# Four couples of the first pair's expert up-products moved from the third step into the end of the second

## The chip, the cores and the metric

One core of a Trainium2 chip. The metric is the device time of one execution, in microseconds. Its engines run side by side and meet at semaphores: TensorE (matrix products; PE in the profile), VectorE (DVE), ScalarE (ACT), GpSimd (POOL), and SyncE (SP), which here only issues DMAs.

## The reference

A vision transformer's first layer over 64 images of 224 x 224, in float32: 16 x 16 patches are embedded into 256 channels (196 tokens, with a class token 197), then attention with 16 heads and a softmax put together from a cubic, then a mixture of four experts (256 to 1024 to 256), whose outputs are weighted by token with a gate of its own.

```python
h = _L0_tok_ref(x, W, b)                       # patches @ W.T + b + pos
h = concatenate([cls_tok, h], axis=1)
h = h + attn(layernorm(h))                     # stablemax3(q @ k.T), all pairs of tokens
h = h + ffn(layernorm(h))
# ffn: u = sigmoid(x @ Wu + bu); k = clip(ceil(4 u), 1, 4)
#      y_e = relu(x @ W1_e + b1_e) @ W2_e + b2_e
#      out = sum over i of where(k >= i, u / i, 0) * y_(s + i - 1) % 4
```

## The kernel before, in words

The 64 images go in 32 pairs; a tile has 394 columns, two images of 197 tokens. Work is laid out in steps, `step(pair)` for pair from -1 to 33. In a step four stages of four pairs stand side by side: attention of pair b = pair, embedding, projections and score minima of f = pair + 1, the experts of n = pair - 1, and the last sums and the rows of t = pair - 2. The order on each engine is written out by hand: every engine has a function `step`, in which helper functions (each a wait and an instruction or a few) are called one behind the other. `first_step` is step(-1), `second_step` is step(0); from step(1), the "third step", there is one common pattern of 16 slots.

Experts: pair n has 16 **couples** c (four experts of four couples), one in a slot. A couple's ups are seven products of 128 x 197 columns (seven products where eight would be the plain way). `up_half_1(c, ends, begins)` (L1349) has three products that end couple c - 1 and one that begins c; `up_half_2` (L1368) has one that begins c and two that end c - 1. Between them stand, on ScalarE, `up_p1`, `up_v`, `up_x` (L673 to L692, copies out of PSUM with bias) and `relu_1` (L694); on VectorE `up_sums_2` and `up_sums_1` (L1090, L1101); on POOL `relu_2` (L563) and `hidden_sums` (L567, four sums that the downs need). The downs of an expert are seven groups of four products, `product(x, k, ...)` (L1381); `PLACES` (L324) gives the half slot in which each stands: group 0 in half slot 2 of the expert after, group 1 in half slot 3, and so on. Group 0 waits for `r1_ready`, group 1 for `t_ready` of the expert's third couple and, ahead of its last product, of its fourth:

```python
if (k, g_from) == (1, 0):
    pe.wait_ge(t_ready, 4 * last - 1)
...
if (k, c) == (1, last):
    pe.wait_ge(t_ready, 4 * last + 3)
```

`gates(n)` (L582) is one copy and six operations or more on POOL that make the token weights of the experts out of `zb` and `ez`; before, it stands in slot 5 of the step. It waits for `sigmoid` and `sigmoid_2` of VectorE (L1080, L1087: a sum and two reciprocals). The weights are read first in `y_weighted`.

Attention and minima: `gap(b, k)` (L1418) is a product of scores, eight in a step, followed by squares, `poly`, a logarithm and an exponential. `lowest(f, k)` (L1431) and `low(f, k)` (L1047) are the score minima: TensorE multiplies, VectorE reduces 99 x 1576 elements, and the next `lowest` waits for that reduction, since both use the same banks. Minima 4 to 7 stand in slots 12 to 15 of a step, and among them, for pair b, `mean2`, `centre2`, `variance2`, `normal_rows2`, `gate_product`, `gate_sum`, `gate_logit`, `zb_of`, then `q_max_of` (L1055), without which the next step's `gap` doesn't start. `project_out` (L1558) stands ahead of minima 4. In `second_step` of TensorE (L1591) the same work of pairs 0 and 1 stands with no expert work among it, since the third step is the first that has any. Five `embed_product` groups of the pair after next stand there too.

SyncE issues all loads in one queue: for a couple `load_x_part` (L383) and `load_z_part` (L390), each behind a wait for products of the couple before the last, and for an expert `load_a` and `load_s`; also the pixels (`load_x`) and the stores.

Of the kernel before, what the change touches and what calls it, by code (L numbers as in the profile page):

```python
# [15 lines left out]
def vit_block(nc, xT, cls_tok, w_tok, b_tok, pos, w_qk, w_v, w_o, b_o, w1, b1, w2, b2, wu, bu,  # L16
# [22 lines left out]
    E, _, _, F = w1.shape  # L39
# [12 lines left out]
    with ExitStack() as ctx:  # L52
# [3 lines left out]
        def sem(name):  # L56
# [254 lines left out]
        def up_first(c):  # L311
# [53 lines left out]
        def _(sp):  # L365
# [67 lines left out]
            def step(pair, has_b, has_f, has_n, has_t):  # L433
                n, t = pair - 1, pair - 2
                for s in range(16):
                    if s == 2 and pair >= 0 and pair + 2 < PAIRS:
                        load_x(pair + 2)
                    c, x = n * STEP + s, n * E + s // 4
                    if has_n and c + 1 < PAIRS * STEP:
                        load_x_part(c + 1)  # L440
                    if has_n:
                        load_z_part(c)
                    if has_n and s % 4 == 2 and x > 0:
                        load_a(x, 0)
                    if s % 4 in (0, 1) and x > 1 and (has_n or has_t and s < 2):
                        load_a(x - 1, (2, 1)[s % 4])
                    if has_n and s % 4 == 2 and 0 < x < FINAL:
                        load_s(x, 1)
                    if has_n and s % 4 == 3 and 0 < x < FINAL:
                        load_s(x, 2)  # L450
                        load_s(x, 0)
                    if has_n and s % 4 == 1 and x > 1:
                        load_s(x - 1, 3)
# [14 lines left out]
        def _(pool):  # L468
# [139 lines left out]
            def step(pair, has_b, has_f, has_n, has_t):  # L608
                b, f, n, t = pair, pair + 1, pair - 1, pair - 2
                for s in range(16):  # L610
                    c = n * STEP + s
                    if s == 0 and has_n:
                        token_sums_4(n)
                    if c >= 2 and (has_n or has_t and s < 2) and (c - 2) // COUPLES < FINAL:
# [3 lines left out]
                    if c >= 1 and (has_n or has_t and s < 1):  # L618
# [17 lines left out]
                    if s in (11, 13) and pair == 0:  # L636
                        for i in (s - 11, s - 10):
# [3 lines left out]
                    x = n * E + s // 4 - 1  # L641
                    if s % 4 == 3 and has_n and x >= 0:
                        y_added(x, 1)
                    if s % 4 == 0 and (has_n and x >= 1 or s == 0 and has_t):
                        y_added(x - 1, 0)
                    if s == 5 and has_n:
                        gates(n)
# [4 lines left out]
        def _(act):  # L652
# [175 lines left out]
            def second_step():  # L828
# [24 lines left out]
                gate_product(0)  # L853
                emb_x(2)

            def step(pair, has_b, has_f, has_n, has_t):
# [7 lines left out]
                def evens(s):  # L864

                    c = n * STEP + s
                    if c >= 2 and (has_n or has_t and s < 2):
                        relu_1(c - 2)
                    if c >= 1 and (has_n or has_t and s == 0):
                        up_x(c - 1)  # L870
                    if has_n:
                        up_p1(c)

                def odds(s):

                    if has_n:
                        up_v(n * STEP + s)

                def downs(s, keep):
                    x = n * E + s // 4 - 1  # L880
                    if has_n and x >= 0:
                        keep(x)

# [8 lines left out]
                for k in range(8):  # L892
# [10 lines left out]
                    if k in (6, 7) and has_b:  # L903
                        halves(b, k - 5)
                    if k == 0 and has_n:
                        ez_of(n)
# [52 lines left out]
        def _(dve):  # L959
# [217 lines left out]
            def second_step():  # L1177
# [37 lines left out]
                zb_of(0)  # L1215
                low(1, 7)
                q_max_of(1, 1)
                emb_sums_2(2)

            def step(pair, has_b, has_f, has_n, has_t):  # L1220
# [6 lines left out]
                def even(s):  # L1227

                    c, x = n * STEP + s, n * E + s // 4 - 1
                    if c >= 1 and (has_n or has_t and s == 0):  # L1230
                        up_sums_2(c - 1)
                    if s % 4 == 3 and has_n and x >= 0:
                        down_sums_2(x)

                def odd_up(s):

                    c = n * STEP + s
                    if c >= 1 and (has_n or has_t and s == 0):
                        up_sums_1(c - 1)

                def odd_down(s):
                    x = n * E + s // 4 - 1
                    if s % 4 == 0 and (has_n and x >= 1 or has_t and s == 0):
                        down_sums_1(x - 1)

                def late(s):
                    x = n * E + s // 4 - 1
                    if s % 4 == 3 and has_n and x >= 0:
                        y_weighted(x, 1)
                    if s % 4 == 0 and (has_n and x >= 1 or has_t and s == 0):  # L1250
                        y_weighted(x - 1, 0)

                for k in range(8):
# [22 lines left out]
                    if k == 1 and has_f:  # L1276
                        centre(f)
                    if k == 1 and has_n:
                        sigmoid(n)
                    if k == 2 and has_n:  # L1280
                        sigmoid_2(n)
# [53 lines left out]
        def _(pe):  # L1335
# [13 lines left out]
            def up_half_1(c, ends, begins):  # L1349
# [241 lines left out]
            def second_step():  # L1591
# [47 lines left out]
                lowest(1, 6, (low_ready, at(1, 8, 6)))  # L1639
                gate_logit(0)  # L1640
                embed_product(2, 3)
                embed_product(2, 4)
                lowest(1, 7, (low_ready, at(1, 8, 7)))
                lows_to_columns(1, 1, (low_ready, at(1, 8, 8)), (q_max_ready, at(1, 4, 2)))

            def step(pair, has_b, has_f, has_n, has_t):
# [7 lines left out]
                def experts(count):  # L1654

                    for j in range(place[0], place[0] + count):
                        c = n * STEP + j // 2
                        ending = c >= 1 and (has_n or has_t and j < 2)
                        if ending or has_n:
                            (up_half_1, up_half_2)[j % 2](c, ending, has_n)  # L1660
                        for i in (0, 1):
                            x = n * E + j // FB - 1 - i
                            if x >= 0 and x < FINAL:
# [220 lines left out]
```

## Time and profile before

| | |
|---|---|
| time of three runs, us | 3929.3, 3930.28, 3931.45 (median 3930.28) |
| the profiled execution's own time, us | 3926.76 |
| its span, first to last instruction, us | 3925.0 |
| mean granted clock of TensorE | 0.996 |
| busy share: TensorE, VectorE, ScalarE, POOL | 98%, 72%, 61%, 72% |
| DMA | 545.55 MB, mean 139 GB/s |

A row of the timeline has the start in us from the span's start, the time that the instruction or the merged group took, the engine, the line of the kernel, the operation, what it writes and reads, the count, and in brackets the idle time of the engine just before it and who ended it. Matrix products overlap, so the distance from one start to the next is what a group costs. PEclk is the granted clock of TensorE as a share of full speed: 1.00 is 2.4 GHz, 0.50 is 1.2 GHz. A product of 197 columns is two instructions in these rows.

### The profile page before, as it was taken

How to read it: one execution, taken by the hardware profiler on the slowest of the kernel's cores; microseconds unless marked ns; L12 is line 12 of the kernel's file. 1: busy time of each engine (PE TensorE's matmuls, PEld its weight loads, DVE VectorE, ACT ScalarE, POOL GpSimd, SP SyncE). 2: the span in 40 equal slices, each digit the busy share in tenths (PEclk: the TensorE clock that was granted, in tenths of full speed). 3: DMA queues.
4: the chain of work that ended last, by engine and by line, in shares of the span. 5: the costliest groups of instructions: out<-in, count | busy, mean ns of one | idle time of the engine just before them, and what ended most of it. 6: DMA issues, size and time to landing. Idle time of an engine off the chain costs nothing.

```text
span 3925.0 us, 86888 instructions
## 1 busy us (share of the span) xinstructions
PE 3863.5 (98%) x30148; PEld 3394.5 (86%) x30148; DVE 2817.5 (72%) x4316; ACT 2379.7 (61%) x4388; POOL 2819.8 (72%) x3543
## 2 busy tenths in 40 slices
PE   7899999999999999999999999999999999999998
PEld 4788888888888888888888888888888888888887
DVE  6777777777777777777777777777777777777763
ACT  5665566655566655666555666556665556665562
POOL 5666777767777667777677776677776777766676
PEclk9999999999999999999999999999999999999999
DMA  7344444444444444444444444444544444444454
GB/s 243 95 136 142 135 134 142 136 140 140 125 140 139 137 139 137 133 144 135 142 138 127 140 139 137 138 134 135 143 135 143 137 129 141 136 140 125 137 149 140
DMA packets 776546, 545.55 MB, mean 139 GB/s; under 512 B 157624, under 2 KB 701752, under 8 KB 775096
## 3 DMA queue, kind: packets, MB, share of 16 engines
q1 hardware_dynamic: 771416, 539.70, 47.0%
q8 instruction: 252, 4.13, 0.4%
q14 instruction: 174, 1.43, 0.1%
q10 hardware_dynamic: 4704, 0.30, 0.1%
HBM read 518.48 MB, written 21.30 MB: 138 GB/s over the span
## 4 chain that ended last, share of the span: by engine, by line
PE 95%; POOL 1%; DVE 1%; ACT 1%; issue 1%; DMA 0%; ACTq 0%; SPq 0%; POOLq 0%; DVEq 0%
PE ps L1343 67%; PE ps L1427 5%; PE ps L1442 5%; PE ps L1456 5%; PE ps L1541 4%; PE ps L1550 3%; PE ps L1558 2%; PE ps L1519 1%; PE ps L1525 1%; PE ps L1531 1%; PE ps L1507 1%; PE ps L1513 1%; ACT probs L716 0%; DVE lows L1052 0%; PE ps L1339 0%
## 5 line engine op out<-in xcount | busy, mean ns | idle before, releaser
L1343 PE MATMUL ps<-xn,w1s 128*128 128x197 f32 x4096 | 909.7, 343 | 4.6 <-ACT hT L681 2.3
L1343 PEld LDWEIGHTS ps<-xn,w1s 128*128 128x128 f32 x4096 | 676.3, 189 | 144.0 <-issue 132.4
L1343 PE MATMUL ps<-hT,w_s 128*128 128x197 f32 x4064 | 783.8, 330 | 7.6 <-issue 7.3
L977 DVE SCALAR_TENSOR_TENSOR probs<-probs,ps 99x788 f32<-99x788 f32 x512 | 483.3, 970 | 322.5 <-ACT probs L716 322.5
L1343 PEld LDWEIGHTS ps<-hT,w_s 128*128 128x128 f32 x4064 | 691.7, 190 | 9.6 <-issue 7.9
L572 POOL TENSOR_TENSOR hT<-hT 128x197 f32<-128x197 f32 x508 | 331.8, 653 | 505.7 <-ACT hT L696 502.5
L1343 PE MATMUL ps<-xt,w1s 128*128 128x197 f32 x3072 | 681.2, 330 | 3.3 <-ACT hT L687 1.7
L565 POOL TENSOR_SCALAR hT<-hT 128x394 f32<-128x394 f32 x512 | 641.2, 1252 | 17.7 <-DVE hT L1099 17.7
L1052 DVE TENSOR_REDUCE lows<-ps 99x8 f32<-99x1576 f32 (+1 forms) x256 | 460.3, 1799 | 218.6 <-PE ps L1442 218.5
L1343 PE MATMUL ps<-hT,w_a 128*128 128x197 f32 x3048 | 591.0, 329 | 0.2 <-DVE yw L1117 0.2
L1343 PEld LDWEIGHTS ps<-xt,w1s 128*128 128x128 f32 x3072 | 538.2, 190 | 35.9 <-DVE hT L1105 3.4
L1343 PEld LDWEIGHTS ps<-hT,w_a 128*128 128x128 f32 x3048 | 519.3, 189 | 0.5 <-DVE yw L1117 0.5
L716 ACT ACTIVATE probs<-ps 99x788 f32<-99x788 f32 x512 | 400.4, 831 | 173.2 <-PE ps L1427 170.6
L1099 DVE TENSOR_TENSOR hT<-ps,up_xs 128x394 f32<-128x394 f32 x512 | 288.2, 563 | 204.5 <-PE ps L1343 161.5
L692 ACT ACTIVATE up_xs<-ps,b1s 128x197 f32<-128x197 f32 x512 | 223.7, 437 | 323.9 <-PE ps L1343 320.0
L687 ACT ACTIVATE hT<-ps,b1s 128x197 f32<-128x197 f32 x512 | 220.4, 430 | 307.6 <-PE ps L1343 307.6
L721 ACT ACTIVATE probs<-probs 99x1576 f32<-99x1576 f32 x256 | 393.9, 1539 | 16.4 <-DVE probs L977 16.4
L725 ACT ACTIVATE probs<-probs 99x1576 f32<-99x1576 f32 x256 | 393.0, 1535 | 1.0
L696 ACT ACTIVATE hT<-hT 128x394 f32<-128x394 f32 x512 | 276.4, 540 | 183.9 <-DVE hT L1105 183.9
L580 POOL TENSOR_TENSOR hT<-hT 128x197 f32<-128x197 f32 x508 | 291.5, 574 | 76.2 <-PE ps L1343 38.9
L1105 DVE TENSOR_TENSOR hT<-ps,hT 128x394 f32<-128x394 f32 x512 | 286.8, 560 | 50.8 <-PE ps L1343 50.8
L606 POOL TENSOR_TENSOR h<-h,yw 128x394 f32<-128x394 f32 x254 | 249.3, 981 | 102.0 <-DVE yw L1126 101.8
(142 smaller groups left out, 6196.7 us busy)
## 6 DMA issues: line engine op xcount, KB each, us to landing
w_s<-w_sums SPq DMA_DIRECT2D x508, 256.0 KB, 3.6
w_a<-in_w SPq DMA_DIRECT2D x384, 256.0 KB, 3.3
w1s<-w_sums SPq DMA_DIRECT2D x512, 192.0 KB, 2.6
w1s<-in_w SPq DMA_DIRECT2D x512, 128.0 KB, 2.3
x<-in_xT SPq DMA_DIRECT2D x30, 1188.0 KB, 7.4
w1s<-in_w SPq DMA_DIRECT2D x512, 64.0 KB, 1.9
w1s<-w_sums SPq DMA_DIRECT2D x512, 64.0 KB, 2.0
out_rows<-rows SPq DMA_DIRECT2D x252, 48.0 KB
```

The costliest lines, as they stand in the source:

```text
L565: nc.gpsimd.tensor_scalar(hidden2(c), hidden2(c), 0.0, None, ALU.max).then_inc(r2_ready, 1)
L572: nc.gpsimd.tensor_tensor(hidden_t(c, 0), b12, b11, ALU.subtract).then_inc(t_ready, 1)
L580: nc.gpsimd.tensor_tensor(hidden_t(c, 2), b21, b12, ALU.subtract).then_inc(t_ready, 1)
L696: nc.scalar.activation(hidden(c), hidden(c), ACT.Relu).then_inc(r1_ready, 1)
L716: nc.scalar.activation(probs[:, k % 4, 4 * half:4 * half + 4, :].rearrange("p (r j) s -> p r (j s)", j=2), ps[0:HB, 2 * half:2 * half + 2, ...
L721: nc.scalar.activation(probs[:, k % 4], probs[:, k % 4], ACT.Ln, bias=6.0).then_inc(ln_ready, 1)
L725: nc.scalar.activation(probs[:, k % 4], probs[:, k % 4], ACT.Exp, scale=-1.0).then_inc(probs_ready, 1)
L977: nc.vector.scalar_tensor_tensor(out=part, in0=part, scalar=3.75, in1=ps[0:HB, 2 * half:2 * half + 2, 0:N], op0=ALU.add, op1=ALU.mult).the ...
L1052: nc.vector.tensor_reduce(out=lows[0:rows, img, half, :].rearrange("p (h x) -> p h x", x=HD)[:, :, carrier_row(o)].rearrange("p (r j) -> p ...
L1099: nc.vector.tensor_tensor(two(hidden2(c)), two(up_second), up_xs[:].unsqueeze(1).broadcast_to((P, 2, S)), ALU.add).then_inc(u2_ready, 1)
L1105: nc.vector.tensor_tensor(hidden(c), up_second, hidden(c), ALU.add).then_inc(u1_ready, 1)
L1343: return mm(place, weights, rows, start=start, stop=True, skip_group_check=True)
```

## The change

The first pair's couples 0 to 3 are taken out of the third step and put at the end of the second step, on all engines; the first pair's other twelve couples stand four slots ahead, in slots 0 to 11 of the third step, with the downs, sums and loads that hang on them; slots 12 to 15 of the third step hold no expert work. From the fourth step on all is as it was. Couple 0 begins behind minima 6 of pair 1, couple 1 behind minima 7, couples 2 and 3 one behind the other at the step's end. `gates(0)` on POOL goes from slot 5 of the third step to the last place of the second. `sigmoid(0)` and `sigmoid_2(0)` go among the second step's last sums on VectorE. On POOL the sums of pair 0 and the pixel sums of pair 2 stand two to four slots ahead, which frees slots 12 to 15. Two places in PSUM change (`low_t` of pair 1), with the waits that belong to them. The diff, without the repetitions of the same pattern (`c = couple_at(pair, s)` in place of `n * STEP + s` on every engine):

```diff
-                      low_t0=U0, low_t1=U1, out0=0, out1=1, mean2=0, var2=0, z=0),
+                      low_t0=Y0, low_t1=Y0, out0=0, out1=1, mean2=0, var2=0, z=0),
...
+        EARLY = 4
+
+        def couple_at(pair, s):
+
+            if pair == 0:
+                return s - (STEP - EARLY) if s >= STEP - EARLY else None
+            if pair == 1:
+                return s + EARLY if s + EARLY < STEP else None
+            return (pair - 1) * STEP + s if pair > 1 else None
...
# POOL
-                    if s == 11 and has_b:
+                    if s == (9 if pair == 0 else 11) and has_b:
                         sum_h2(b)
-                    if s == 13 and has_b:
+                    if s == (10 if pair == 0 else 13) and has_b:
                         sum_squares2(b)
...
-                    if s == 15 and has_b:
+                    if s == (11 if pair == 0 else 15) and has_b:
                         token_sums(b)
...
-                    if s == 5 and has_n:
+                    if pair == 0 and s == 15:
+                        gates(0)
+                    if s == 5 and has_n and n > 0:
                         gates(n)
# ScalarE, second_step
                 emb_x(2)
+                up_p1(0)
+                up_v(0)
+                ez_of(0)
+                up_x(0)
+                up_p1(1)
+                up_v(1)
+                for c in range(2, EARLY):
+                    relu_1(c - 2)
+                    up_x(c - 1)
+                    up_p1(c)
+                    up_v(c)
# VectorE, second_step
                 low(1, 7)
+                up_sums_2(0)
                 q_max_of(1, 1)
+                up_sums_1(0)
                 emb_sums_2(2)
+                up_sums_2(1)
+                sigmoid(0)
+                up_sums_1(1)
+                up_sums_2(2)
+                sigmoid_2(0)
+                up_sums_1(2)
# TensorE
                 if begins:
                     pe.wait_ge(xn2_ready, c // STEP + 1)
-                    pe.wait_ge(zb_ready, 1)
...
                 lowest(1, 6, (low_ready, at(1, 8, 6)))
-                gate_logit(0)
+                up_half_1(0, False, True)
+                up_half_2(0, False, True)
+                gate_logit(0, (q_max_ready, at(1, 4, 2)))
                 embed_product(2, 3)
                 embed_product(2, 4)
                 lowest(1, 7, (low_ready, at(1, 8, 7)))
-                lows_to_columns(1, 1, (low_ready, at(1, 8, 8)), (q_max_ready, at(1, 4, 2)))
+                up_half_1(1, True, True)
+                lows_to_columns(1, 1, (low_ready, at(1, 8, 8)), (zb_ready, 1))
+                up_half_2(1, True, True)
+                for c in range(2, EARLY):
+                    up_half_1(c, True, True)
+                    up_half_2(c, True, True)
```

## Rows read from the trace of the kernel before

**Rows 1.** The page: span, busy time by engine, one kind of DMA issue (median us to landing).

```profile
span 3925.0 us, 86888 instructions
...
PE 3863.5 (98%) x30148; PEld 3394.5 (86%) x30148; DVE 2817.5 (72%) x4316; ACT 2379.7 (61%) x4388; POOL 2819.8 (72%) x3543
...
w1s<-w_sums SPq DMA_DIRECT2D x512, 192.0 KB, 2.6
```

**Rows 2.** Windows: stretch, its length, busy us (instructions) by engine, PEclk, DMA share, GB/s.

```profile
130.00:152.00 22.00, 17.11 (x150) 12.25 (x143) 18.43 (x25) 21.54 (x31) 14.26 (x17) 1.00 0.41 125
206.00:240.20 34.20, 34.20 (x241) 30.58 (x239) 22.96 (x31) 12.04 (x29) 20.77 (x29) 1.00 0.38 110
2000.00:2500.00 500.00, 499.97 (x3915) 440.71 (x3914) 365.71 (x557) 302.16 (x562) 361.13 (x456) 1.00 0.47 136
3872.00:3875.00 3.00, 2.91 (x9) 2.94 (x10) 0.00 (x0) 0.30 (x1) 2.84 (x5) 0.50 0.03 5
```

**Rows 3.** Timeline of TensorE, third and fourth step: start, us, instruction, [idle before].

```profile
203.32 2.87 PE L1558 MATMUL ps<-att,wo 128*128 128x394 f32 x8
...
237.07 1.16 PE L1343 MATMUL ps<-aux,wtok 128*128 128x196 f32 x6
238.07 0.49 PE L1343 MATMUL ps<-xt,w1s 128*128 128x197 f32 x2
...
240.16 0.93 PE L1427 MATMUL ps<-q_max,k_one 32*99 32x197 f32 x16
...
323.38 2.87 PE L1558 MATMUL ps<-att,wo 128*128 128x394 f32 x8
```

**Rows 4.** Timeline of TensorE, end of the second step and first gap product of the third.

```profile
114.97 0.93 PE L1442 MATMUL ps<-k_one,q_max 32*99 32x197 f32 x16 [1.58 <-DVE lows L1052]
115.83 0.93 PE L1531 MATMUL ps<-hc,ones 128*128 128x394 f32 x2
...
118.68 0.93 PE L1442 MATMUL ps<-k_one,q_max 32*98 32x197 f32 x16
121.53 0.39 PE L1339 MATMUL ps<-ident,lows 99*128 99x99 f32 x2 [1.92 <-DVE lows L1052]
121.76 0.52 PE L1343 MATMUL ps<-xn,w1s 128*128 128x197 f32 x2
123.27 1.65 PE L1427 MATMUL ps<-q_max,k_one 32*99 32x197 f32 x16 [0.99 <-DVE q_max L1060]
```

**Rows 5.** Timeline of VectorE, second and third step.

```profile
115.95 1.80 DVE L1052 TENSOR_REDUCE lows<-ps 99x8 f32<-99x1576 f32 x1 [0.59 <-PE ps L1442]
...
121.95 1.16 DVE L1060 SCALAR_TENSOR_TENSOR q_max<-ps,head_mask,q_max 128x394 f32<-128x394 f32 x2 [0.48 <-PE ps L1339]
...
134.82 1.40 DVE L1085 RECIPROCAL ez<-ez 128x200 f32<-128x200 f32 x1
...
212.44 0.97 DVE L1009 TENSOR_TENSOR hc<-h,ps 128x788 f32<-128x788 f32 x1
...
226.65 0.56 DVE L1019 TENSOR_TENSOR rt<-rt,rstd 128x394 f32<-128x394 f32 x1
...
230.66 0.63 DVE L1073 SCALAR_TENSOR_TENSOR hc<-xn,small,hc 128x394 f32<-128x394 f32 x1 [1.22 <-ACT hc L783]
```

**Rows 6.** Timeline of ScalarE, third step.

```profile
135.71 0.44 ACT L681 ACTIVATE hT<-ps,b1s 128x197 f32<-128x197 f32 x1
```

**Rows 7.** Timeline of POOL, third step.

```profile
154.02 0.61 POOL L572 TENSOR_TENSOR hT<-hT 128x197 f32<-128x197 f32 x1 [2.09 <-ACT hT L696]
...
156.40 1.19 POOL L565 TENSOR_SCALAR hT<-hT 128x394 f32<-128x394 f32 x1
157.53 0.94 POOL L594 COPY w_e<-ez 128x400 f32<-128x400 f32 x1
...
169.02 0.62 POOL L572 TENSOR_TENSOR hT<-hT 128x197 f32<-128x197 f32 x1
```

**Rows 8.** Timeline of TensorE, step(32), the last with expert work.

```profile
3872.09 2.97 PE L1343 MATMUL ps<-hT,w_s 128*128 128x197 f32 x8 [6.61 <-issue]
```

More of the change, by code:

```diff
@@ L437, in step @@
                         load_x(pair + 2)
[L438 to L453, printed above, removed]
+                    c = couple_at(pair, s)
+                    if c is not None:
+                        x, q, live = c // COUPLES, c % COUPLES, c < PAIRS * STEP
+                        if c + 1 < PAIRS * STEP:
+                            load_x_part(c + 1)
+                        if live:
+                            load_z_part(c)
+                        if live and q == 2 and x > 0:
+                            load_a(x, 0)
+                        if q in (0, 1) and x > 1 and c < PAIRS * STEP + 2:
+                            load_a(x - 1, (2, 1)[q])
+                        if live and q == 2 and 0 < x < FINAL:
+                            load_s(x, 1)
+                        if live and q == 3 and 0 < x < FINAL:
+                            load_s(x, 2)
+                            load_s(x, 0)
+                        if live and q == 1 and x > 1:
+                            load_s(x - 1, 3)
                     if n == LAST and s == 8:
@@ L610, in step @@
                 for s in range(16):
[L611 to L614, printed above, removed]
+                    c = couple_at(pair, s)
+                    if c is not None and c % STEP == 0 and c < PAIRS * STEP:
+                        token_sums_4(c // STEP)
+                    if c is not None and 2 <= c and (c - 2) // COUPLES < FINAL:
                         hidden_sums(c - 2)
@@ L617, in step @@
                         sum_squares(f)
-                    if c >= 1 and (has_n or has_t and s < 1):
+                    if c is not None and 1 <= c <= PAIRS * STEP:
                         relu_2(c - 1)
@@ L631, in step @@
                         pixel_sums(pair + 2, (6, 7, 9, 10).index(s))
-                    if s == 11 and has_b:
+                    if s == (9 if pair == 0 else 11) and has_b:
                         sum_h2(b)
-                    if s == 13 and has_b:
+                    if s == (10 if pair == 0 else 13) and has_b:
                         sum_squares2(b)
-                    if s in (11, 13) and pair == 0:
-                        for i in (s - 11, s - 10):
+                    if s in (9, 10) and pair == 0:
+                        for i in (2 * s - 18, 2 * s - 17):
                             pixel_sums(2, i)
-                    if s == 15 and has_b:
+                    if s == (11 if pair == 0 else 15) and has_b:
                         token_sums(b)
[L641 to L645, printed above, removed]
-                    if s == 5 and has_n:
+                    if c is not None:
+                        x = c // COUPLES - 1
+                        if c % 4 == 3 and c < PAIRS * STEP and x >= 0:
+                            y_added(x, 1)
+                        if c % 4 == 0 and x >= 1 and c <= PAIRS * STEP:
+                            y_added(x - 1, 0)
+                    if pair == 0 and s == 15:
+                        gates(0)
+                    if s == 5 and has_n and n > 0:
                         gates(n)
@@ L864, in evens @@
                 def evens(s):
-                    c = n * STEP + s
-                    if c >= 2 and (has_n or has_t and s < 2):
+                    c = couple_at(pair, s)
+                    if c is None:
+                        return
+                    if 2 <= c < PAIRS * STEP + 2:
                         relu_1(c - 2)
-                    if c >= 1 and (has_n or has_t and s == 0):
+                    if 1 <= c <= PAIRS * STEP:
                         up_x(c - 1)
-                    if has_n:
+                    if c < PAIRS * STEP:
                         up_p1(c)
                 def odds(s):
-                    if has_n:
-                        up_v(n * STEP + s)
+                    c = couple_at(pair, s)
+                    if c is not None and c < PAIRS * STEP:
+                        up_v(c)
                 def downs(s, keep):
-                    x = n * E + s // 4 - 1
-                    if has_n and x >= 0:
-                        keep(x)
+                    c = couple_at(pair, s)
+                    if c is not None and COUPLES <= c < PAIRS * STEP:
+                        keep(c // COUPLES - 1)
                 def relus(count):
@@ L904, in step @@
                         halves(b, k - 5)
-                    if k == 0 and has_n:
+                    if k == 0 and has_n and n > 0:
                         ez_of(n)
@@ L1227, in even @@
                 def even(s):
-                    c, x = n * STEP + s, n * E + s // 4 - 1
-                    if c >= 1 and (has_n or has_t and s == 0):
+                    c = couple_at(pair, s)
+                    if c is None:
+                        return
+                    if 1 <= c <= PAIRS * STEP:
                         up_sums_2(c - 1)
-                    if s % 4 == 3 and has_n and x >= 0:
-                        down_sums_2(x)
+                    if c % 4 == 3 and COUPLES <= c < PAIRS * STEP:
+                        down_sums_2(c // COUPLES - 1)
                 def odd_up(s):
-                    c = n * STEP + s
-                    if c >= 1 and (has_n or has_t and s == 0):
+                    c = couple_at(pair, s)
+                    if c is not None and 1 <= c <= PAIRS * STEP:
                         up_sums_1(c - 1)
                 def odd_down(s):
-                    x = n * E + s // 4 - 1
-                    if s % 4 == 0 and (has_n and x >= 1 or has_t and s == 0):
-                        down_sums_1(x - 1)
+                    c = couple_at(pair, s)
+                    if c is not None and c % 4 == 0 and 2 * COUPLES <= c <= PAIRS * STEP:
+                        down_sums_1(c // COUPLES - 2)
                 def late(s):
[L1247 to L1251, printed above, removed]
+                    c = couple_at(pair, s)
+                    if c is None:
+                        return
+                    if c % 4 == 3 and COUPLES <= c < PAIRS * STEP:
+                        y_weighted(c // COUPLES - 1, 1)
+                    if c % 4 == 0 and 2 * COUPLES <= c <= PAIRS * STEP:
+                        y_weighted(c // COUPLES - 2, 0)
                 for k in range(8):
@@ L1277, in step @@
                         centre(f)
-                    if k == 1 and has_n:
+                    if k == 1 and has_n and n > 0:
                         sigmoid(n)
-                    if k == 2 and has_n:
+                    if k == 2 and has_n and n > 0:
                         sigmoid_2(n)
@@ L1656, in experts @@
                     for j in range(place[0], place[0] + count):
[L1657 to L1660, printed above, removed]
+                        c = couple_at(pair, j // 2)
+                        if c is None:
+                            continue
+                        ending, begins = 1 <= c <= PAIRS * STEP, c < PAIRS * STEP
+                        if ending or begins:
+                            (up_half_1, up_half_2)[j % 2](c, ending, begins)
                         for i in (0, 1):
-                            x = n * E + j // FB - 1 - i
+                            x = c // COUPLES - 1 - i
                             if x >= 0 and x < FINAL:
```

## The prediction

> **What bounds the kernel now.** I read the page's head first: TensorE is busy 3863.5 of 3925.0 us [rows 1], so only some 61 us of its idle time can be won at all. Then the windows: deep inside the span TensorE is busy 499.97 of 500 us; in the first stretch of the third step (130 to 152) only 17.11 of 22; in that step's last four slots (206 to 240.2) all of 34.20, at full clock [rows 2]. The reader is to see that a delay anywhere is kept (no later stretch has slack to take it up), and that TensorE work is worth moving only out of full stretches into empty ones. Then the timeline, for the places: where the gaps of TensorE lie at the end of the second step [rows 4], and the same marks in the third and fourth steps [rows 3]. I call step(0) the second step, step(1) the third, step(2) the fourth.
>
> **What the change moves.** The products (one 197-column product is two instructions) cost 0.333 us: six instructions start 1.00 us before the next group [rows 3]. A couple has 7 (2 that begin it, 5 that end it). Moved ahead of the third step are 4x2 + 3x5 = 23, and its first call now has 4 instead of 1. The other couples of the pair, and the downs that hang on them, stand four slots ahead, so slots 12 to 15 of the third step have no expert work: 28 products of ups and 28 of downs leave it, 18.7 us. Nothing is added or left out; the total of TensorE's work is the same. So the change is worth (idle before) less (idle after), and I walk through the three places.
>
> **1. End of the second step.** Before, from the last minima but one, TensorE waits 1.58, 1.92 and 0.99 us, and the third step's first gap product starts at 123.27 [rows 4]. After, the 1.58 stays, since it stands ahead of the first up. Couple 0's first half goes at 115.8; its second waits for ScalarE's copy of the first, 0.44 us and the hand-over [rows 6] (idle 0.7). The gate logit and two embed products follow, then the last minima at 120.0 in place of 118.68. Couple 1's first half (1.3 us) covers most of VectorE's 1.80 us reduction [rows 5], leaving 0.65. What stands behind has no cover: couples 2 and 3 come after the last minima, one behind the other, and each half waits for a chain of ScalarE (three copies of 0.44 [rows 6] behind a relu of twice the columns, about 0.5) and VectorE (two sums of about 0.56, q_max 1.16, and the two reciprocals of 1.40 [rows 5], which now stand between these sums). I get waits of 0.1, 0.3, 0.55, 0.15, 1.0, 0.6 and 0.45 and the gap product at 133.05. SyncE's loads move too: each couple's loads are issued on the end of the one before but one and land 2.6 us after the issue [rows 1]; couples here are about 3.5 us long, issue and landing about 4 us from up_half_2(c-1), and I find them on time by a few tenths. Cost of the stretch: 133.05 - 123.27 = **+9.8** us, of which 26 products are 8.7: the idle time has grown by 1.1, not shrunk.
>
> **2. Slots 0 to 11 of the third step.** They now hold the same work as those of the fourth, but for three products (1.0 us) of an expert that doesn't exist. From the first gap product to project_out the fourth takes 323.38 - 240.16 = 83.22 [rows 3], so 82.2; before, this stretch took 203.32 - 123.27 = 80.05 [rows 3, 4]. To the 82.2 I add one new wait. gates(0) moves on POOL from slot 5 to the end of the second step, ahead of hidden_sums(2), relu_2(3), sum_h(2) and hidden_sums(3). It occupies POOL from 157.53 to 169.02, 11.5 us; a hidden_sums takes 2.4 and a relu_2 1.15 [rows 7]. It can't start before sigmoid_2 and relu_2(2), about 133.15. So hidden_sums(2) starts at 144.65 and its third result is there at 146.5; then relu_2, sum_h (about 0.9) and hidden_sums(3), third result at 150.95. TensorE comes to product (0, 1), the second downs product, at about 141.4, and it needs the first for its first three factors and the other for its fourth: waits of 5.2 and 3.45, together 8.65 us. In slot 5, before, gates stood behind the last hidden_sums of an expert, which is why no wait of that size shows there. The nearest row of such a block is in step(32): some 10 us behind its gates TensorE stood 6.61 us ahead of this same product, and its eight instructions then took 2.97 us [rows 8], at a clock of 0.50 [rows 2]. Bounds of the stall: nothing (if TensorE came to it 9 us later than I walk, or POOL were free), and 11.5, all of gates. I take 8.65. The stretch: 82.2 + 8.65 - 80.05 = **+10.8**.
>
> **3. Slots 12 to 15 of the third step.** Before, 240.16 - 203.32 = 36.84 from project_out to the next gap product, without idle time. After, it is a serial chain: project_out 2.7, h2 0.95, minima product 0.86, reduction 1.85, mean2 0.75, centre 1.0, q_max 1.15, minima 0.9, reduction 1.85, variance2 0.7, an embed product 1.0, minima 0.85, reduction 1.85, normal rows to gate sum 4.64 (226.65 to the end of the row at 230.66), reduction 1.8, transposes and logit 1.0, two embed products 2.0, the fourth step's first call 1.3: 27.2 us [rows 3 to 5] (mean2 and variance2 by the logit, which has their shape). TensorE has 36.84 - 18.7 = 18.1 us of work in it, so 9 idle. **-9.6**.
>
> Sum: 9.8 + 10.8 - 9.6 = +11.0. **The clock**: the only later idle stretch as long as the new one was followed by half clock (0.50, [rows 2, 8]): 2.97 for eight instructions in place of 1.33, and about 2.7 us lost until full clock was back. Before has a smaller loss at 123.27, where the first gap product takes 1.65 in place of 0.93 [rows 3, 4]; that is inside the 80.05 already. Between nothing and two falls of 2.7, I take one, behind the stall: **+13.7**.
>
> The Trainium skill (TensorE: Matmul & The Clock Gate, Part 1: The HAM clock gate) says that half rate is the gate's default and that activity releases it. By that rule the thin stretch of place 3 would lose clock too, and the sum would be a fall more; the trace agrees as to the two levels, but whether 18 us of work in 27 is thin enough no row shows.
>
> The profiled run took 3926.76 us, 1.76 around its span; the median is 3930.28, 3.5 above it. The sum is a difference, so I add it to the median: 3944.0.
>
> **Rivals.**
> *No stall of gates*: without stall and fall the sum is 11.0 - 8.65 = +2.4, 3932.7. It needs POOL to reach hidden_sums(2) and (3) by 141.4. For it: before, hidden behind long slots, gates never showed in the middle of the span. Against: POOL is in order, and 133.15 + 11.5 is past it. 0.13.
> *Thinner still*: the clock falls in place 3 as well, and the couples' loads or POOL's operations beside VectorE's are late by a microsecond or two: 11.0 + 5.4 + 2 = +18.4, 3948.7. 0.17.
> *The fill works (faster)*: if the third step's last four slots were paced by TensorE's own 18.1 us without the couples, place 3 would give 18.7 in place of 9.6, and with no stall the change would be 2.4 - 9.1 = -6.7; with the 1.1 of place 1 filled as well -7.8, 3922.5. It decides if the chain of place 3 is below 20 us. Against: four reductions of 1.80 with their minima alone are 10.8, and normal rows to gate sum stand between two of them. 0.05.
> *It isn't what it says*: the moved couples stand only partly among the minima (couples 2 and 3 stand behind); that is in place 1 and no rival of its own.
>
> **Numbers.** Forecast 0.65 (3944.0, its own range 3939 to 3948), no stall 0.13, thinner 0.17, fill 0.05. Range of 8 in 10: 3934 to 3950: the top takes in half of the thinner case, the bottom reaches to a stall of which most is hidden. About 0.2% (7.9 us) is what a measurement of this kernel can tell from no change. Slower by more: forecast and thinner, 0.81. Within: no stall, and what is lost if stall and clock are both small, 0.14. Faster: 0.05.
>
> **What the profile after would show.** First gap product near 133; gates on POOL from 133 to 145; TensorE idle ahead of the first w_s products, some 5 and 3.5 us, put down to POOL's hT, and PEclk below 1 behind them; about 9 idle us in the last 24 of the third step, behind lows, q_max and hc; from the fourth step on, everything as before, later by 11 to 14. Wrong would be: no wait for POOL in slot 1; or a full TensorE in the last four slots.

## The result and the profile after

The changed kernel takes 3951.03 us (median of 6 runs, 3946.61 to 3951.92), the one before 3929.19 (6 runs): 1.0053 of the time before, 95% interval 1.0043 to 1.0063, +21.8 us. That is slower, as forecast, but past the range (3934 to 3950) and 1.6 times the 13.7 us of the forecast.

The page of the kernel after, its head:

```profile
span 3949.8 us, 86889 instructions
...
PE 3880.0 (98%) x30148; PEld 3406.0 (86%) x30148; DVE 2815.3 (71%) x4316; ACT 2380.7 (60%) x4388; POOL 2812.1 (71%) x3543
```

Against [rows 1] the instruction counts of the engines are the same, and TensorE is busy 16.5 us *longer*. The same products took longer: that is the first sign of the clock. Some 9.6 us of it stand in the three stretches below, 3.0 in the first 105 us, where the clock differs from profile to profile (see Open). Idle time grew by 24.8 - 16.5 = 8.3.

The windows of the kernel after (columns as in [rows 2]): the three places where the clock fell, and between them a stretch for comparison:

```profile
117.00:139.00 22.00, 19.68 (x118) 14.95 (x118) 13.00 (x17) 6.90 (x17) 10.26 (x14) 0.84 0.28 76
...
151.00:163.00 12.00, 9.39 (x34) 8.00 (x38) 1.54 (x2) 3.95 (x7) 10.01 (x15) 0.57 0.14 42
...
180.00:230.00 50.00, 50.00 (x436) 44.45 (x435) 36.95 (x67) 33.73 (x66) 32.00 (x43) 1.00 0.44 129
...
231.00:264.00 33.00, 22.49 (x151) 16.23 (x149) 18.11 (x23) 5.25 (x11) 6.11 (x9) 0.90 0.08 22
```

The timeline of TensorE after, its marks and waits in the three places. The rows up to 138.32 are the end of the second step and the first gap product of the third, as in [rows 4]:

```profile
108.67 0.93 PE L1482 MATMUL ps<-k_one,q_max 32*99 32x197 f32 x16
...
117.09 1.53 PE L1482 MATMUL ps<-k_one,q_max 32*99 32x197 f32 x16 [1.58 <-DVE lows L1081]
118.55 1.02 PE L1384 MATMUL ps<-xn,w1s 128*128 128x197 f32 x2
120.19 0.99 PE L1384 MATMUL ps<-xn,w1s 128*128 128x197 f32 x2 [0.61 <-ACT hT L696]
120.97 1.52 PE L1571 MATMUL ps<-hc,ones 128*128 128x394 f32 x2
122.29 2.05 PE L1384 MATMUL ps<-aux 128*128 128x196 f32 x6
...
125.27 0.92 PE L1482 MATMUL ps<-k_one,q_max 32*98 32x197 f32 x16
...
133.27 0.57 PE L1384 MATMUL ps<-xt,w1s 128*128 128x197 f32 x2 [0.51 <-DMA w1s<-w_sums]
...
138.32 0.93 PE L1467 MATMUL ps<-q_max,k_one 32*99 32x197 f32 x16
...
151.59 2.34 PE L1384 MATMUL ps<-hT,w_s 128*128 128x197 f32 x6 [4.43 <-POOL hT L588]
155.95 1.03 PE L1384 MATMUL ps<-hT,w_s 128*128 128x197 f32 x2 [2.01 <-POOL hT L588]
156.77 1.52 PE L1547 MATMUL ps<-xn,mean_w 128*128 128x394 f32 x2
...
231.21 2.87 PE L1598 MATMUL ps<-att,wo 128*128 128x394 f32 x8
...
237.89 0.90 PE L1559 MATMUL ps<-xn,mean_w 128*128 128x394 f32 x2 [2.00 <-DVE lows L1081]
...
241.13 0.92 PE L1482 MATMUL ps<-k_one,q_max 32*98 32x197 f32 x16 [1.15 <-DVE q_max L1089]
244.06 1.65 PE L1565 MATMUL ps<-xn,mean_w 128*128 128x394 f32 x2 [2.01 <-DVE lows L1081]
...
250.17 3.56 PE L1590 MATMUL ps<-wv,xn 128*99 128x256 f32 x8 [1.92 <-DVE lows L1081]
...
258.23 0.39 PE L1380 MATMUL ps<-ident,lows 99*128 99x99 f32 x2 [2.55 <-DVE lows L1081]
...
263.23 0.93 PE L1467 MATMUL ps<-q_max,k_one 32*99 32x197 f32 x16
```

Two kinds of loss stand in these rows. In brackets are the waits: 4.43 and 2.01 us for POOL, 10.5 in the last four slots of the third step, with one of 0.88 that is not shown. In the second column are durations: the minima product that takes 0.93 elsewhere takes 1.53, a logit 1.52 in place of 0.93 [rows 4], the six instructions on `aux` 2.05 in place of 1.16 (compare [rows 3]), the v product (L1590) 3.56, in place of 1.97 at full clock in a kernel below.

POOL after, around the gates:

```profile
137.17 1.19 POOL L577 TENSOR_SCALAR hT<-hT 128x394 f32<-128x394 f32 x1
138.31 0.91 POOL L606 COPY w_e<-ez 128x400 f32<-128x400 f32 x1
...
149.77 0.60 POOL L584 TENSOR_TENSOR hT<-hT 128x197 f32<-128x197 f32 x1
...
152.12 1.20 POOL L577 TENSOR_SCALAR hT<-hT 128x394 f32<-128x394 f32 x1
153.29 0.88 POOL L492 TENSOR_TENSOR xn<-h 128x394 f32<-128x394 f32 x1
...
155.36 0.53 POOL L588 TENSOR_TENSOR hT<-hT 128x197 f32<-128x197 f32 x1
```

The block from 138.31 to 149.77 is gates(0), 11.5 us; hidden_sums(2), relu_2(3), sum_h(2) and hidden_sums(3) queue behind it, and TensorE resumes at 151.59 and 155.95, each time on the third result of a hidden_sums (L588).

For all kernels the time is read in three stretches, from four marks on TensorE: the start of minima 4 of the second step, the first gap product of the third, project_out of the third, the first gap product of the fourth. In the kernel after these are 108.67, 138.32, 231.21 and 263.23. A is place 1 of the prediction, B place 2, C place 3. They leave out the first 105 us, where the profiles differ by up to 4 us at equal code. "Sum against before" is A + B + C less that of the kernel before, from one profile each; "median against before" is that of all runs, each kernel against the runs of before that were made with it. Neither holds to better than some 3 us, for the reason given under Open.

| kernel | A: to first gap product | B: to project_out | C: to next gap product | sum against before | median against before |
|---|---|---|---|---|---|
| before | 16.72 | 80.05 | 36.84 | | |
| walked in the prediction, without clock | 26.5 | 90.9 | 27.2 | +11.0 | |
| after | 29.65 | 92.89 | 32.02 | +21.0 | +21.8 |
| gates in slot 2 | 26.71 | 89.15 | 35.04 | +17.3 | +14.2 |
| four early, hole in slots 0 to 3 | 24.96 | 84.83 | 36.84 | +13.0 | +11.9 |
| after, TensorE kept busy | 26.70 | 90.13 | 28.90 | +12.1 | +11.4 |
| two early, hole in slots 0 and 1 | 21.18 | 88.49 | 36.84 | +12.9 | +10.4 |
| four early, hole first, gates in slot 5 | 27.90 | 77.42 | 36.84 | +8.6 | +6.4 |
| two early, gates in slot 5 | 18.22 | 81.37 | 36.84 | +2.8 | +0.7 |
| gates in three parts | 29.63 | 85.93 | 32.01 | +14.0 | +13.8 |
| parts, and TensorE kept busy | 26.70 | 85.92 | 28.91 | +7.9 | +8.3 |
| before, TensorE kept busy | 16.71 | 78.74 | 36.84 | -1.3 | -4.0 |
| two early, kept busy | 18.23 | 80.03 | 36.84 | +1.5 | +1.2 |

### The profile page after: what moved, and what is told of

Read it like the earlier page. It is cut to its first block, busy times and chain, and to the rows that moved or that the text cites. A ratio compares the mean times of both kernels' runs of the same rounds, so it can differ in the third digit from the quotient of the medians.

```text
span 3949.8 us, 86889 instructions
## 1 busy us (share of the span) xinstructions
PE 3880.0 (98%) x30148; PEld 3406.0 (86%) x30148; DVE 2815.3 (71%) x4316; ACT 2380.7 (60%) x4388; POOL 2812.1 (71%) x3543
## 4 chain that ended last, share of the span: by engine, by line
PE 93%; POOL 2%; issue 1%; DVE 1%; ACT 0%; POOLq 0%; ACTq 0%; DVEq 0%
PE ps L1384 66%; PE ps L1467 5%; PE ps L1482 5%; PE ps L1496 5%; PE ps L1581 4%; PE ps L1590 3%; PE ps L1598 2%; PE ps L1565 1%; PE ps L1559 1%; PE ps L1571 1%; PE ps L1547 1%; PE ps L1553 1%; POOL hT L577 0%; POOL w_e L612 0%; PE ps L1380 0%
## 5 line engine op out<-in xcount | busy, mean ns | idle before, releaser
L736 ACT ACTIVATE probs<-probs 99x1576 f32<-99x1576 f32 x256 | 393.8, 1538 | 17.3 <-DVE probs L1006 17.3
```

Source lines behind the costliest of these rows:

```text
L736: nc.scalar.activation(probs[:, k % 4], probs[:, k % 4], ACT.Ln, bias=6.0).then_inc(ln_ready, 1)
```

## The experiments

**Gates in slot 2.** Undo one part: the POOL block.

```diff
-                    if pair == 0 and s == 15:
+                    if pair == 1 and s == 2:
                         gates(0)
```

> The changed kernel with one call moved: gates(0) on POOL stands in slot 2 of the third step, behind sum_squares(2), instead of at the end of the second. Theory (POOL's 11.5 us block makes the two waits of 4.43 and 2.01 us ahead of product (0, 1), and the half clock behind them costs another 4.2): both go, TensorE's idle time in the first 20 us of the third step falls from 6.4 to under 1, PEclk is 1.00 there; 3951 - 10.6 = 3940.4, and up to 3 us more if VectorE's y_weighted(0, 1) in slot 3 now waits for the gates. Rival (the waits are late sums of ScalarE and VectorE, put down to POOL): the waits stay, 3948 to 3951.

Measured: 3942.95, 1.0038 (1.0024 to 1.0053). Both waits for POOL are gone, so the block made them. In their place came the wait that the expectation had named, but of 5.17 us for "up to 3":

```profile
165.78 1.68 PE L1384 MATMUL ps<-xn,w1s 128*128 128x197 f32 x4 [5.17 <-DVE hT L1128]
```

VectorE stood 4.76 us ahead of y_weighted(0, 1), which needs the gates, with up_sums behind it on its queue. The experts of this order want the gates by slot 3; the block doesn't fit between. Stretch A has no slow clock in this profile and is 26.71, with nothing changed in it. C has more of it, 35.04, with nothing changed in it either: there mean2 (L1559) already takes 1.65 us, in the kernel after 0.90.

**Hole in slots 0 to 3.** The same early couples, but the other twelve in their old slots.

```diff
             if pair == 1:
-                return s + EARLY if s + EARLY < STEP else None
+                return s if s >= EARLY else None
```

> The changed kernel, but the first pair's other couples keep their old slots 4 to 15 of the third step, so that slots 0 to 3 are the empty ones and not 12 to 15. Theory (the empty slots cost what their serial chain takes beyond TensorE's own work, and the minima with the norm have the longest chain, 32.0 us for 18.1 us of work; the scores in slots 0 to 3 have about 4.6 us a slot against 5.3 us before): slots 12 to 15 take 36.8 again, slots 0 to 3 about 18 in place of 25.5, the block of gates(0) stands beside the empty slots and costs nothing, some clock is lost there (about 2 us): 3929 + 11.6 - 7.5 + 2 = about 3935. Rival (an empty stretch costs the same wherever it is): only the stall goes, 3940.

Measured: 3940.73, 1.0033 (1.0021 to 1.0044), a miss of the expected 3935. It is the rival's number, but not the rival's reason, since the stall did not go. C is 36.84 again, as the theory has it. But the gates cost more here, not nothing: their block now stands ahead of sum_h(2), and with no expert work TensorE comes to mean(2) early. TensorE and POOL of this kernel:

```profile
144.97 1.68 PE L1547 MATMUL ps<-xn,mean_w 128*128 128x394 f32 x2 [9.23 <-POOL xn L492]
```

```profile
132.65 0.94 POOL L606 COPY w_e<-ez 128x400 f32<-128x400 f32 x1
...
144.03 0.88 POOL L492 TENSOR_TENSOR xn<-h 128x394 f32<-128x394 f32 x1
```

I had looked only at what the block delays for the experts, not for the norm.

**TensorE kept busy.** The changed kernel with products of no use in its gaps (`keep_busy(count, ...)`: so many products of 128 x 118 columns into PSUM columns that nobody reads), 8 in A, 26 in B, 41 in C, such as

```diff
+                keep_busy(6, U1, (vt2_ready, 1))
                 lowest(1, 6, (low_ready, at(1, 8, 6)))
```

> The changed kernel with 75 additional products of 118 columns (about 0.2 us each, results never read) on TensorE, in the gaps of the three places only: 8 at the end of the second step, 26 at the two waits for POOL, 41 in the last four slots of the third step. The waits themselves are as they were. Theory (half clock behind the idle stretches costs 2.7, 4.2 and 3.2 us in the three places): PEclk stays at 1.00 in them and the time falls by 6 to 10 us, to 3941 to 3945, though TensorE does 15 us more work. Rival (the waits alone make the time, the clock has no part): 3951, or up to 4 us more where the additional products run past the wait.

Measured: 3940.2, 1.0029 (1.0018 to 1.004), 10.8 us less than the changed kernel of the first runs, with 75 products more. All seven runs (up to 3942.26) lie below all six of the changed kernel (from 3946.61). Its windows in the three places:

```profile
117.00:137.00 20.00, 18.00 (x129) 13.94 (x128) 13.91 (x18) 6.89 (x17) 11.21 (x14) 1.00 0.31 86
149.00:160.00 11.00, 9.23 (x68) 8.16 (x67) 1.90 (x3) 4.98 (x9) 9.44 (x14) 1.00 0.15 42
226.00:256.00 30.00, 29.32 (x234) 24.08 (x232) 18.29 (x23) 5.25 (x11) 6.03 (x9) 1.00 0.09 26
```

The clock stands at 1.00 in all three, and the stretches fall by 2.95, 2.76 and 3.12 us, 8.8 in all. The slow clock is thus a cause and not a companion: nothing was changed but that TensorE had work. The rival is out. How it works in B, this kernel first and the changed kernel below:

```profile
149.58 1.27 PE L1384 MATMUL ps<-hT,w_s 128*128 128x197 f32 x6 [0.46 <-POOL hT L588]
...
153.93 0.60 PE L1384 MATMUL ps<-hT,w_s 128*128 128x197 f32 x2 [1.31 <-POOL hT L588]
...
157.79 0.93 PE L1469 MATMUL ps<-q_max,k_one 32*99 32x197 f32 x16
```

```profile
162.60 0.93 PE L1467 MATMUL ps<-q_max,k_one 32*99 32x197 f32 x16
```

POOL's results come at the same times, 13.3 and 17.65 us behind the first gap product (136.28 here). From the second of them to the gap product TensorE takes 3.86 us (153.93 to 157.79), in the changed kernel 6.65 (155.95 to 162.60): these 2.8 are what the clock costs in B.

**Two couples early, hole in slots 0 and 1.** `EARLY = 2` on top of the hole-first kernel; sigmoid and sigmoid_2 stand behind each other.

> As the second kernel of this set, but with two couples moved instead of four: couples 0 and 1 stand among the last minima of the second step, slots 0 and 1 of the third step are empty. Theory (couples 2 and 3 behind the last minima have no cover and only fill their own chain): the first gap product comes about 6 us earlier than with four couples, at 1 to 3 us more than before the change; the two empty slots give about 1 to 3 back: 3928 to 3932. Rival (what costs is that any up work stands among the minima at all): 3935 or more.

Measured: 3939.2, 1.0026 (1.0014 to 1.0038), a miss: the stretch sum is +12.9 where at most 3 was expected. A is 21.18, 4.5 us more than before the change, where 1 to 3 were expected; it has slow clock in it, which the 24.96 of four couples has not (without it, 18.22 in a kernel below). In B TensorE waited for the same block again, now 9.58 us. So the miss is not evidence about ups among minima, and another kernel was made to tell.

```profile
145.19 1.68 PE L1543 MATMUL ps<-xn,mean_w 128*128 128x394 f32 x2 [9.58 <-POOL xn L492]
```

**Gates back in slot 5**, in both hole-first kernels, as before the change.

```diff
-                    if pair == 0 and s == 15:
-                        gates(0)
-                    if s == 5 and has_n and n > 0:
+                    if s == 5 and has_n:
                         gates(n)
```

> As the kernel with the hole in slots 0 to 3 (four couples early), but gates(0) on POOL back in slot 5 of the third step, where it stood before the change. There TensorE stood 9.23 us ahead of mean(2), for sum_h(2) behind the gates. Theory (that wait is POOL's block alone): it goes, with the half clock behind it (about 2 us); 3940.7 - 11 = 3929 to 3931, the first gap product 8.2 us later than before the change and all of it given back in slots 0 to 3. Rival (sum_h would be late anyway, or VectorE's chain takes its place): 3936 or more.

Measured: 3935.54, 1.0016 (1.0006 to 1.0025), a miss of the expected 3929 to 3931 and near the rival. The wait of 9.23 is 2.35 and now for VectorE's probs. B is 77.42. The empty slots give back 80.05 - 77.42 = 2.6 us, not 8.2: in slots 2 and 3 gap products came 6.1 and 6.75 us apart, not 4.6, with waits for centre's hc, probs and rt and slow clock (1.65 for a gap product). In slots 0 to 3 the waits are 5.1 us for probs and 1.9 for the norm (hc, rt); I had counted only the scores at full clock. Which of the two chains paces these slots wasn't told apart. A has slow clock here, 27.90, at the code that took 24.96 in the hole-first kernel. TensorE of this kernel:

```profile
144.62 0.97 PE L1545 MATMUL ps<-xn,mean_w 128*128 128x394 f32 x2 [2.35 <-DVE probs L1004]
...
146.76 1.65 PE L1465 MATMUL ps<-q_max,k_one 32*99 32x197 f32 x16 [1.16 <-DVE hc L1031]
```

> As the kernel with two couples early and the hole in slots 0 and 1, but gates(0) back in slot 5. There the wait was 9.58 us. Theory: it goes; the first gap product 1.6 to 4.5 us later than before the change (the larger value with half clock at the last minima), 1 to 2 us given back in slots 0 and 1; 3928 to 3931, no difference from the kernel before that can be told. Rival: 3935 or more.

Measured: 3929.76, 1.0007 (0.9997 to 1.0016): no difference of the medians that can be told, though four of the ten runs took 3934 to 3936, with a mean clock of 0.992 or 0.993 where the other six (3928.8 to 3929.9) have 0.994 or 0.995. Against the kernel with the gates early B is 7.1 us shorter (88.49 to 81.37): that is the block and the clock behind it. A is 3.0 shorter at the same code, only because the clock fell in that profile and not in this. Couples 0 and 1, the ones that do stand among the minima, cost 1.5 us in A (18.22 against 16.72) for 8 products, 2.7 us, moved in: the gaps do take 1.2 us of them. But B, with that work out of it, is 1.3 us longer than before and not shorter: the empty slots lose more than the gaps gave.

**Gates in three parts**, one in each of the slots 0, 1, 2 of the third step; the rest as in the changed kernel.

```diff
-                    if pair == 0 and s == 15:
-                        gates(0)
+                    if pair == 1 and s < 3:
+                        gates(0, (s + 1,))
```

> The changed kernel with gates(0) cut into its three parts (some 4.5, 3.6 and 3.6 us on POOL), one at the end of each of the slots 0, 1 and 2 of the third step, in place of one block of 11.5 us at the end of the second. Moved whole to slot 2 it left a wait of 5.17 us on TensorE, for VectorE that stood 4.76 us ahead of y_weighted(0, 1). Theory (only the block's length counts, not its work): neither wait is over 1.5 us, the stretch from the first gap product to project_out takes 82 to 85 us in place of 92.9, the whole 3937 to 3940. Rival (POOL's work in these slots is too much however it is cut): waits of 3 us or more for hT remain, 3942 or more.

Measured: 3942.88, 1.0036 (1.0023 to 1.0049). One wait is left, 1.96 us ahead of product (0, 1), a little over the bound; the one of 5.17 for VectorE is gone. B fell by 7.0, from 92.89 to 85.93. The total is over the expected 3937 to 3940 and in the rival's range, without the rival's waits: to reach it B alone would have had to give 11 to 14 us, since A (29.63) and C (32.01) are as in the changed kernel, slow clock and all. Behind the wait TensorE takes 5.54 us to the gap product (150.94 to 156.48) in place of 3.86, so 1.7 us of B are clock.

```profile
150.94 0.60 PE L1387 MATMUL ps<-hT,w_s 128*128 128x197 f32 x2 [1.96 <-POOL hT L588]
```

**Parts, and TensorE kept busy** in A and C, with the same edits as above.

> The one before with the additional products that keep TensorE busy at the end of the second step (8) and in slots 12 to 15 of the third (41). Theory: PEclk 1.00 in both, the end of the third step takes 29 us from project_out to the next gap product, and what is left is the serial chains alone: 9.8 - 8 + 2 = +4 to +6 over the kernel before, 3933 to 3935. Rival (the clock has no part): as the one before, 3937 or more.

Measured: 3937.44, 1.002 (1.0011 to 1.0029), +8.3, a few us over the expectation, which had counted on 2 us for B's remainder (it is 5.9: the 82.2 of the prediction is itself 2.2 over 80.05, and 3.7 of wait and clock). By its number alone the rival, 3937 or more, would stand as well. The stretches decide: A and C are 26.70 and 28.91, as in the kept-busy kernel to 0.01, B is 85.92 for the 85.93 without the additional products, and the median is 5.4 us below that kernel's.

**Before, TensorE kept busy**, 18 products in its own three gaps.

```diff
+                keep_busy(6, U1, (vt2_ready, 1))
                 lowest(1, 6, (low_ready, at(1, 8, 6)))
...
+                keep_busy(8, U1)
                 lows_to_columns(1, 1, (low_ready, at(1, 8, 8)), (q_max_ready, at(1, 4, 2)))
...
+                if pair == 1:
+                    keep_busy(4, Y0, (zb_ready, 1))
                 if has_b:
                     gap(b, 0, (low_ready, at(b, 8, 8)), (zb_ready, at(n, 1, 1)), (q_max_ready, at(b, 4, 4)))
```

> The kernel before the change, with 18 additional products of 118 columns in its own three gaps: 6 ahead of minima 6, 8 ahead of the last transposes of the second step, 4 ahead of the first gap product of the third. Theory (the half clock behind these gaps, seen in the first gap product's 1.65 us, costs about 1.5 us): that product takes 0.93, the stretch from it to project_out 78.5 in place of 80.05; 3927 to 3928, at the edge of what can be measured. Rival (the additional products delay as much as the clock gives): 3929 to 3931.

Measured: 3925.95 (11 runs, 3923.55 to 3931.63), 0.9992 (0.9983 to 1.0): the lowest median of all, at the edge of what can be told from no change. The stretches show 1.3 us, all in B (78.74 for an expected 78.5). Its window over the end of the second step, and that of the kernel before:

```profile
115.00:127.00 12.00, 11.65 (x109) 9.93 (x109) 8.03 (x9) 2.04 (x5) 2.61 (x2) 1.00 0.01 2
```

```profile
115.00:127.00 12.00, 9.09 (x74) 7.21 (x75) 7.30 (x9) 2.46 (x5) 1.36 (x2) 0.86 0.01 2
```

**Two early, kept busy**: gates in slot 5, 8 additional products in A and 18 in the empty slots.

> Two couples early, hole in slots 0 and 1, gates in slot 5, with 26 additional products in the gaps: 8 at the end of the second step, 18 ahead of gap product 1 and mean(2) in the hole. Theory: no half clock in either, so the sum of the serial chains alone: first gap product 1.5 us later than before the change, 81.4 less about 1.5 to project_out; 3928 to 3930, no gain over the kernel before. Rival (two couples do fill the gaps and only the clock hid it): 3926 or less.

Measured: 3931.11, 1.0004 (0.9995 to 1.0013). No gain over the kernel before, whose own kept-busy version is ahead of it by 2.8 us in the stretches. The clock did not stay up throughout, as the expectation had it: it fell once in B, behind a wait without additional products.

```profile
139.96 1.68 PE L1547 MATMUL ps<-xn,mean_w 128*128 128x394 f32 x2 [1.56 <-POOL xn L497]
```

From there to the next gap product are 3.82 us, in the kept-busy kernel before 2.19, so about 1.6 of the 2.8 are clock. The rest still isn't a gain: filling these gaps with real work has no measurable worth here.

## Why the prediction was right in direction and short in size

**Place 1** (+9.8 walked; A 26.5): right where the clock stayed up, 26.70 and 26.71. The first waits came as named (0.61 for 0.7, 0.39 for 0.65), and the two couples behind the last minima have no cover, as said. But behind the last minima the walk has eight waits of 3.8 us in all, and the profiles two of 0.35, the 0.39 and a load that is 0.5 to 0.7 us late: 1.8 us idle of 13.07. The products there took the other 2 us, more than the 0.333 each of the walk. That the stretch agrees to 0.2 us is in part luck.

**Place 2** (+10.8; B 90.9): the POOL block behind gates(0) is shown by moving and by cutting it. Counted from the first gap product, POOL's third results came at 13.2 and 17.6 us for my 13.45 and 17.9. TensorE was there 0.5 us later, and with the clock kept up B is 90.13, so the stall costs 7.9 us over the 82.2 where I had 8.65. In the changed kernel it shows as 4.43 + 2.01 = 6.4 of waiting, and the three factors between at half clock (2.34 us in place of 1.27) fill the time that I had counted as waiting. Behind it the clock cost 2.76, for the one fall of 2.7 in the forecast: this place was right.

**Place 3** (-9.6; C 27.2): the chain without slow clock takes 28.90; 1.7 us missed. 0.8 of it is the fourth step's first call, walked as 1.3, while [rows 3] has it at 2.09 (238.07 to 240.16): two products of downs stand in it. The rest is in the chain, whose waits come a few tenths late each. The waits for lows and q_max are as named; none for hc stands there, and one of 0.88 for h does.

The three together, clock kept up, are 26.70 + 90.13 + 28.90: +12.1 for my +11.0.

**The step that failed is the term of the clock**: "Between nothing and two falls of 2.7, I take one, behind the stall". The clock fell in all three places (shown by keeping TensorE busy, not only by the rows), and cost 2.95, 2.76 and 3.12 us: 8.8 for my 2.7. The size of one fall was right, the number of falls was not; those of places 1 and 3, which I had put at nothing, are 6.1 us. With the 1.1 by which the walk was short that is the whole difference of +21.0 to +13.7. I had taken the one row after a single long wait [rows 8] as the pattern, and asked of each place whether one wait was as long. The rows of before held the other pattern: behind 1.58, 1.92 and 0.99 us with work between, the gap product took 1.65 [rows 4]. Places 1 and 3 are of that kind: place 3 has six waits of 0.9 to 2.6 us in 32.

The Trainium skill (TensorE: Matmul & The Clock Gate, Part 1: The HAM clock gate), cited in the prediction, says that activity releases half rate. The trace agrees: the granted clock was 0.89 in place 3 (231.21 to 263.23) and 1.00 there once the additional products filled its gaps. I had priced what follows from it in the rival "thinner still", at 0.17 and with a fall in place 3 only; both were too small.

**Rivals.** No stall of gates: out, by the waits. The fill works: out; neither kernel that moves two couples alone is faster than the kernel before (+0.7, and +1.2 with additional products, by the medians). Thinner still: the nearest, and its mechanism is the shown one; but the fall in place 1 is missing from it, and of its 2 us for late loads and operations the runs show 0.5 to 0.7, for one load.

**Open:** the runs of one kernel spread over 4 to 9 us, and the profiles differ by up to 4 us in the first 105 us, with granted clocks of 0.84 to 0.90 there at equal code. Whether the clock falls at a given place varies too. In seven profiles couple 0 stands behind minima 6 without additional products; the clock fell there in four (the A of 29.65, 29.63, 27.90 and 21.18) and not in three (26.71, 24.96, 18.22), while of the three profiles with additional products there it fell in none. C at one code took 32.02, 32.01 and 35.04. So each fall is shown, but how often each comes can't be said from single profiles, and a forecast would have to give it as a spread. It wasn't tried to keep TensorE busy in the first 100 us.

## What to carry to other kernels

Where one engine is full, work moved into its gaps elsewhere is worth only what the serial chain around the gap leaves free. The hole that it leaves behind has a chain of its own, and both have to be walked: here place 3 lost 18.7 us of work and gave back 4.8 (7.9 with the clock kept up). A long block moved on an in-order side engine must be checked against every consumer queued behind it (here the experts' sums, the norm's sums and the weights' reader, each of which in turn became the wait). And a stretch that gets thin on TensorE can pay twice, in its waits and in the clock of the work between them, here also where no single wait was over 2.6 us.

## What the runs showed of the hardware

Additional products whose results nobody reads made the kernel faster: 75 of them, some 18 us of TensorE work (ten in a row took 2.49 us), took 10.8 us off the changed kernel. The clock fell to the lower of its two levels (0.50, 1.2 GHz) not only behind a wait of 4.4 us but also where waits of 1.6 and 2.0 us stood with short products between them, and in the same code sometimes not: the minima product behind the same wait of 1.58 us took 1.53 us in the kernel after and 0.93 in the one with the gates in slot 2.
